# Pair products and their sums in TensorE tiles of 64 rows by 32 columns

**Profile.** How to read it: one execution, slowest core, us unless ns; L and a number is a source line. 1 busy time by engine, 2 the same in 40 slices (tenths; PEclk the granted TensorE clock), 3 DMA queues, 4 the chain that set the end, 5 groups by cost and what they waited for, 6 DMA issues and landing times.

```text
span 433.1 us, 11854 instructions
## 1 busy us (share of the span) xinstructions
PE 414.0 (96%) x5140; PEld 297.0 (69%) x5140; DVE 304.9 (70%) x319; ACT 82.7 (19%) x199; POOL 243.0 (56%) x260
## 2 busy tenths in 40 slices
PE   5579999989999999899999999999999999999997
PEld 3348999656777766677777667777776799965442
DVE  0127777777878898879889998889999888850000
ACT  1232305130030032112000603030005011201222
POOL 5777777777777777777777777777770000000000
PEclk9889999999999999999999999999999999999999
DMA  6897111111112333434334433344342100000000
GB/s 193 302 316 267 28 30 31 26 24 30 28 25 41 77 76 77 81 74 86 75 76 82 88 74 77 78 81 93 79 77 56 35 5 4 3 2 2 0 0 1
DMA packets 64246, 30.35 MB, mean 70 GB/s; under 512 B 50913, under 2 KB 57905, under 8 KB 64194
## 3 DMA queue, kind: packets, MB, share of 16 engines
q1 hardware_dynamic: 55458, 20.14, 18.4%
q0 software_dynamic: 8192, 8.40, 9.9%
q10 hardware_dynamic: 544, 1.05, 0.7%
HBM read 24.32 MB, written 5.25 MB: 68 GB/s over the span
## 4 chain that ended last, share of the span: by engine, by line
PE 90%; DMA 2%; POOL 2%; issue 2%; DVE 2%; ACT 1%; SPq 1%; ACTq 0%; DVEq 0%
PE t_ps L430 51%; PE acc L448 26%; PE t_ps L475 10%; POOL gathered L382 2%; PE tp L401 2%; DMA gathered<-tbl_dram,idx 1%; PE tp L406 1%; DVE prod L535 1%; SPq L335 1%; DMA idx<-ids_dram 1%; ACT xt L570 1%; DMA xt<-squares_dram 1%; PE t_ps L504 0%; DVE b_fold L544 0%; ACT w_eff L570 0%
## 5 line engine op out<-in xcount | busy, mean ns | idle before, releaser
L535 DVE TENSOR_TENSOR prod<-t_ps,xt 128x1024 f32<-128x1024 f32 (+1 forms) x248 | 272.1, 1144 | 73.9 <-PE t_ps L430 69.5
L382 POOL DMA_INDIRECT gathered<-tbl_dram,idx x256 | 242.8, 948 | 81.0 <-issue 76.5
L430 PE MATMUL t_ps<-xt,kres 64*128 64x256 f32 (+1 forms) x2480 | 237.3, 342 | 6.1 <-ACT xt L570 3.8
L430 PEld LDWEIGHTS t_ps<-xt,kres 64*128 64x128 f32 x2480 | 197.7, 188 | 45.4 <-issue 23.8
L448 PE MATMUL acc<-prod,sel 128*32 128x256 f32 (+1 forms) x2480 | 120.7, 339 | 0.0
L448 PEld LDWEIGHTS acc<-prod,sel 128*32 128x32 f32 x2480 | 69.6, 110 | 42.0 <-issue 8.7
L570 ACT ACTIVATE mixed<-xt 64x256 f32<-64x256 f32 (+2 forms) x140 | 55.4, 395 | 33.0 <-DMA xt<-squares_dram 26.0
L570 ACT ACTIVATE pij<-acc 128x256 f32<-128x256 f32 (+1 forms) x20 | 6.8, 341 | 200.9 <-PE acc L448 200.9
L475 PE MATMUL t_ps<-pij,w_eff 128*128 128x512 f32 x64 | 28.0, 595 | 0.0
L535 DVE TENSOR_TENSOR prod<-t_ps,mixed 128x1024 f32<-128x1024 f32 (+1 forms) x20 | 20.1, 1003 | 7.5 <-PE t_ps L430 4.0
L475 PEld LDWEIGHTS t_ps<-pij,w_eff 128*128 128x128 f32 x64 | 12.0, 190 | 14.7 <-issue 14.5
(11 more groups left out here) (13 smaller groups left out, 12.7 us busy)
## 6 DMA issues: line engine op xcount, KB each, us to landing
kres<-kres_dram SPq DMA_DIRECT2D x9, 768.0 KB, 6.2
gathered<-tbl_dram,idx POOLq DMA_INDIRECT x256
squares_dram<-turned SPq DMA_DIRECT2D x128, 32.0 KB
xt<-squares_dram SPq DMA_DIRECT2D x32, 128.0 KB
squares_dram<-turned SPq DMA_DIRECT2D x64, 16.0 KB
xt<-squares_dram SPq DMA_DIRECT2D x16, 64.0 KB
pij<-w_pair_dram ACTq DMA_DIRECT2D x1, 512.0 KB, 4.1
pij<-w_dram ACTq DMA_DIRECT2D x1, 512.0 KB, 5.2
```

The source lines that it names most:

```text
L382: pool.indirect_dma_start(out=gathered[b % GSLOTS][:, t, DIM * half:DIM * (half + 1)], out_offset=None, in_=tables[f], in_offset=bass.Indi ...
L430: mm = pe.matmul(t_ps[:, i % TBUFS, h, s * rows:(s + 1) * rows], kres[64 * h:64 * h + 64, (first + s) * P:(first + s + 1) * P], xt[64 * h: ...
L535: last = nc.vector.tensor_tensor(to[:, :, s:s + at, :], t[:, :, s:s + at, :], factors(i, s, at), ALU.mult)
```

**Timings so far.**

| what | value |
|---|---|
| time, median of 3 runs | 435.34 us (434.84 to 435.65) |
| the profiled execution: its time, its span | 434.91 us, 433.1 us |
| PE, matmuls, busy | 414.0 us, 96% of the span, 5140 instructions |
| PEld, weight loads, busy | 297.0 us, 69%, 5140 instructions |
| DVE busy | 304.9 us, 70% |
| POOL busy | 243.0 us, 56% |
| ACT busy | 82.7 us, 19% |
| chain that ended last | products 51%, sums 26%, tower 10% or more, all on PE |
| products (L430) | 2480 matmul instructions, 237.3 us busy |
| sums (L448) | 2480 matmul instructions, 120.7 us busy |
| one product instruction, median | 376 ns at 256 columns, 272 ns at 128 |

**Computes.**

```python
e = jnp.stack([tbl_0[ids[:, 0]], ..., tbl_31[ids[:, 31]]], axis=1)   # (1024, 32 fields, 64)
rows, cols = np.triu_indices(32, k=1)                                # 496 pairs of fields
p, q = e[:, rows, :], e[:, cols, :]
pij = jnp.einsum('bpe,dpe,bpd->bp', p, kernel, q)                    # kernel (64, 496, 64)
z = pij @ W.T + b                                                    # W (256, 496)
h = jnp.concatenate([z, dense_ctx], axis=1)                          # dense_ctx (1024, 16)
h = jnp.maximum(h @ W_top1 + b_top1, 0.0)                            # (272, 512)
h = jnp.maximum(h @ W_top2 + b_top2, 0.0)                            # (512, 256)
y = h @ W_top3                                                       # (256, 1)
```

**Change tried.** All products and sums in tiles of 64 rows and 32 columns.

A product of 64 rows by 128 columns becomes four of 64 by 32; with both centres that is eight matmuls a step. A sum of 128 rows by 32 columns becomes two of 64 rows by 32, the first leaf's into one bank and the second leaf's into another; a part of a pass that is summed before it is stored has 64 steps, not 32. The bank that the transposes had goes to the sums, and the transposes and weight folds (events) take their turn in the three product buffers. Rows of `pij` are ordered anew, and the loads that fill its free rows follow.

```diff
+COLS = 32
...
-Q_STEPS = 32
+PART_STEPS = 64
...
-    quad = s // 2
-    return P * (quad // 16) + 32 * (2 * (s % 2) + h) + 2 * (quad % 16) + half
-
-
-
-FREE_ROW, FREE_ROWS = 28, DENSE // 4
-assert pij_row(NSTEPS - 1, 0, 1) % 32 == FREE_ROW - 1
+    return P * (2 * (s // PART_STEPS) + half) + COLS * (2 * (s % 2) + h) + s // 2 % COLS
...
+USERS = [(kind, n) for i in range(NM) for kind, n in (
+    [("event", e) for e in EVENTS_BEFORE.get(i, ())] + [("macro", i)]
+    + [("event", e) for e in EVENTS_PRE.get(i, []) + EVENTS_POST.get(i, [])])]
+USE_OF = {user: n for n, user in enumerate(USERS)}
+assert USERS[-TBUFS:] == [("macro", i) for i in range(NM - TBUFS, NM)]
...
-        acc = ctx.enter_context(nc.psum_tensor("acc", [P, 512], F32))
-        tp = ctx.enter_context(nc.psum_tensor("tp", [P, 512], F32))
-
-        banks = [t_ps[:, (NM + i // 2) % TBUFS, i % 2, :] for i in range(2 * TBUFS)]
+        acc = ctx.enter_context(nc.psum_tensor("acc", [P, 2, 512], F32))
+
+        banks = [t_ps[:, (len(USERS) + i // 2) % TBUFS, i % 2, :] for i in range(2 * TBUFS)]
+
+        def buffer(kind, n):
+            return t_ps[:, USE_OF[kind, n] % TBUFS]
...
+            def wait_for_buffer(kind, n):
+                use = USE_OF[kind, n]
+                if use >= TBUFS:
+                    kind, n = USERS[use - TBUFS]
+                    pe.wait_ge(prod_ready if kind == "macro" else tp_stored, n + 1)
+
             def event(e):
                 kind, what = EVENTS[e]
                 for _ in range(WARM_UPS.get(e, 0)):
-                    pe.matmul(acc[:, 0:P], ident[:], ident[:], start=True, stop=True)
-                if e:
-                    pe.wait_ge(tp_stored, e)
+                    pe.matmul(acc[:, 0, 0:P], ident[:], ident[:], start=True, stop=True)
+                wait_for_buffer("event", e)
+                to = buffer("event", e)
                 if kind == "x":
                     for n, b in enumerate(what):
                         pe.wait_ge(block_in[b % GSLOTS], landed(b))
                         for t in range(tiles_in(b)):
-                            at = (n * tiles_in(b) + t) * P
-                            mm = pe.transpose(tp[:, at:at + P], gathered[b % GSLOTS][:, t, :], ident[:])
+                            mm = pe.transpose(to[:, n, P * t:P * (t + 1)], gathered[b % GSLOTS][:, t, :], ident[:])
                 else:
                     if what == 0:
                         pe.wait_ge(w_in, 32)
                     for c in range(2):
-                        mm = pe.matmul(tp[:], wp_sb[:, c, P * what:P * (what + 1)], w1_sb[:, c, :],
+                        mm = pe.matmul(to[:, 0, :], wp_sb[:, c, P * what:P * (what + 1)], w1_sb[:, c, :],
                                        start=(c == 0), stop=(c == 1))
                 mm.then_inc(tp_filled, 1)
...
-                if i >= TBUFS:
-                    pe.wait_ge(prod_ready, i - TBUFS + 1)
+                wait_for_buffer("macro", i)
+                to = buffer("macro", i)
                 for s in range(k):
-                    for h in range(2):
-                        centre = STEPS[first + s][3 + h][0]
-                        mm = pe.matmul(t_ps[:, i % TBUFS, h, s * rows:(s + 1) * rows],
-                                       kres[64 * h:64 * h + 64, (first + s) * P:(first + s + 1) * P],
-                                       xt[64 * h:64 * h + 64, centre // 2, XT_AT[p]:XT_AT[p] + rows],
-                                       start=True, stop=True)
+                    for c in range(0, P, COLS):
+                        for h in range(2):
+                            centre = STEPS[first + s][3 + h][0]
+                            at = (first + s) * P + c
+                            mm = pe.matmul(to[c:c + COLS, h, s * rows:(s + 1) * rows],
+                                           kres[64 * h:64 * h + 64, at:at + COLS],
+                                           xt[64 * h:64 * h + 64, centre // 2, XT_AT[p]:XT_AT[p] + rows],
+                                           start=True, stop=True)
                 mm.then_inc(t_ready, 1)
...
             def sum_over_e(g):
-                p, q = quarter_of(GROUPS[g][0])
+                p, part = part_of(GROUPS[g][0])
                 rows = PASS_ROWS[p]
-                if g and quarter_of(GROUPS[g - 1][0]) != (p, q):
-                    pe.wait_ge(pij_ready, p * QUARTERS + q)
+                if g and part_of(GROUPS[g - 1][0]) != (p, part):
+                    pe.wait_ge(pij_ready, p * QUARTERS + 2 * part)
                 pe.wait_ge(prod_ready, GROUPS[g][-1] + 1)
                 for i in GROUPS[g]:
                     _, first, k = MACROS[i]
                     for s in range(k):
-                        c = (first + s) // 2 % 16
+                        c = (first + s) // 2 % COLS
                         for h in range(2):
-                            col = 2 * ((first + s) % 2) + h
-                            mm = pe.matmul(acc[32 * col:32 * col + 32, 0:rows], sel[:, 30 - 2 * c:62 - 2 * c],
-                                           prod[:, i % PRODS, h, s * rows:(s + 1) * rows],
-                                           start=(c == 0), stop=(c == 15 or first + s >= NSTEPS - 2))
+                            col = COLS * (2 * ((first + s) % 2) + h)
+                            for half in range(2):
+                                side = slice(64 * half, 64 * half + 64)
+                                mm = pe.matmul(acc[col:col + COLS, half, 0:rows], sel[side, COLS - 1 - c:2 * COLS - 1 - c],
+                                               prod[side, i % PRODS, h, s * rows:(s + 1) * rows],
+                                               start=(c == 0), stop=(c == COLS - 1 or first + s >= NSTEPS - 2))
                 mm.then_inc(summed, 1)
...
-                         for x in (prod[:, i % PRODS, :, :], t_ps[:, i % TBUFS, :, :]))
+                         for x in (prod[:, i % PRODS, :, :], buffer("macro", i)))
...
-                                tp[:, 0:k * PASS_ROWS[p]].rearrange("p (k n) -> p k n", k=k))
+                                buffer("event", e)[:, 0:k, 0:PASS_ROWS[p]])
                 else:
-                    last = copy(w_eff[:, what, :], tp[:])
+                    last = copy(w_eff[:, what, :], buffer("event", e)[:, 0, :])
...
             def store_pij(g):
-                p, q = quarter_of(GROUPS[g][0])
+                p, part = part_of(GROUPS[g][0])
                 act.wait_ge(summed, g + 1)
-                copy(pij[:, q, PASS_AT[p]:PASS_AT[p] + PASS_ROWS[p]], acc[:, 0:PASS_ROWS[p]]).then_inc(pij_ready, 1)
+                copy(pij[:, 2 * part:2 * part + 2, PASS_AT[p]:PASS_AT[p] + PASS_ROWS[p]], acc[:, :, 0:PASS_ROWS[p]],
+                     ).then_inc(pij_ready, 2)
...
-    sel = np.zeros((P, 62), np.float32)
-    sel[0:64, 30] = 1.0
-    sel[64:128, 31] = 1.0
+    sel = np.zeros((P, 2 * COLS - 1), np.float32)
+    sel[:, COLS - 1] = 1.0
```

More of the change, by code:

```diff
@@ L66, with part_of @@
 PRODS = 8
+COLS = 32
 QUARTERS = 4
-Q_STEPS = 32
+PART_STEPS = 64
 GROUP = 4
 LAG = TBUFS
-def quarter_of(i):
+def part_of(i):
     p, s, _ = MACROS[i]
-    return p, s // Q_STEPS
+    return p, s // PART_STEPS
 def groups():
     out = []
-    for _, members in itertools.groupby(range(NM), quarter_of):
+    for _, members in itertools.groupby(range(NM), part_of):
         members = list(members)
@@ L94 @@
 GROUP_OF = {i: g for g, members in enumerate(GROUPS) for i in members}
-QUARTER_END = [g for g, members in enumerate(GROUPS)
-               if g + 1 == len(GROUPS) or quarter_of(members[0]) != quarter_of(GROUPS[g + 1][0])]
+PART_END = [g for g, members in enumerate(GROUPS)
+            if g + 1 == len(GROUPS) or part_of(members[0]) != part_of(GROUPS[g + 1][0])]
 SUMS_BEHIND = {members[-1] + LAG: g for g, members in enumerate(GROUPS) if members[-1] + LAG < NM}
@@ L103, in pij_row @@
 def pij_row(s, h, half):
-    quad = s // 2
-    return P * (quad // 16) + 32 * (2 * (s % 2) + h) + 2 * (quad % 16) + half
-FREE_ROW, FREE_ROWS = 28, DENSE // 4
-assert pij_row(NSTEPS - 1, 0, 1) % 32 == FREE_ROW - 1
+    return P * (2 * (s // PART_STEPS) + half) + COLS * (2 * (s % 2) + h) + s // 2 % COLS
+FREE_ROW, FREE_ROWS = 30, DENSE // 4
+assert pij_row(NSTEPS - 1, 0, 1) % 32 == FREE_ROW - 1 and 2 * (32 - FREE_ROW) == FREE_ROWS
 NB = NPASS * BLOCKS
@@ L254, in build @@
         ident = sb("ident", [P, P])
-        sel = sb("sel", [P, 62])
+        sel = sb("sel", [P, 2 * COLS - 1])
         idx = sb("idx", [P, BATCH // P, FIELDS], I32)
@@ L304, in load_k, with free_rows @@
                 sp.dma_start(kres[:, a * P:b * P], kres_in[:, a * P:b * P]).then_inc(k_in[c], 16)
-            def free_rows(x, g):
-                return x[32 * g + FREE_ROW:32 * g + 32, QUARTERS - 1, :]
+            def free_rows(x, g, cols):
+                return x[32 * g + FREE_ROW:32 * g + 32, QUARTERS - 2:, cols]
             ids_at = ids.rearrange("(t p) f -> p t f", p=P)
@@ L326, in _ @@
```

(10 more changed lines are left out.)

**Effect.** Run time went up by 21.3%.

The changed kernel takes 527.85 us (526.13 to 531.1, 4 runs) where the kernel before takes 435.5 us (434.84 to 435.73): 1.213 times as long, 95% interval 1.207 to 1.220, 92 us slower.

What follows compares the result with a forecast made beforehand. TensorE was taken to bound the kernel where the change acts. Savings of 12 us (256-row groups) and 4 us (last pass), less 1.3 us for transposes: 435.3 - 16 + 1.3 = about 420.5 us, range 408 to 450.

Steps and rivals of the forecast that it cites:

- A group is 24 turns of the array, and about 0.4 us of it is lost at changes of tile shape: TensorE, 256-row group: 5.52 us, of which 24 turns of 213 ns take 5.12 us; 0.40 us lost mostly between products and sums.
- the 0.27 us that were counted: 256-row passes: each of 46 groups was to get 0.27 us shorter with one tile shape, 12 us in all.
- 0.5 us were counted: Last pass, 128 rows: each of 8 groups was to get 0.5 us shorter with one tile shape.
- 12 us were forecast: Gain of the 256-row passes: 46 groups at 0.27 us each.
- The last pass gains 4 us: Last pass, 128 rows: 8 groups, each 0.5 us shorter, were to save 4 us.
- The first pass, which was to give little: First pass: it waits for gathers, so it was to gain little; no size given.
- Three times the instructions fit, since four loads and four matmuls begin within 0.04 us: TensorE: it can take three times the instructions, judged from a burst of four loads and four matmuls within 0.04 us.
- The other side: TensorE can't take three times the instructions: 31 ns a pair, kernel about 545 us; slower by over 0.2%, chance 0.35.
- The price of transposes in product buffers, 1 to 2 us: First two passes: transposes that hold a product buffer were to cost 1 to 2 us.

**Why the prediction was wrong.**

The change splits each product of 64 rows by 128 columns into four tiles and each sum into two, so that eight run at once. It was forecast to bring the kernel from 435.3 to 420.5 us, and it took 527.85 us. Some words first: a group is four macros' products and four macros' sums, a pair is one weight load with its matmul, a block is 256 instructions (128 pairs), and a turn is the time in which the tiles that run side by side take in their columns once (213 ns at 256 columns, 107 ns at 128; an estimate from the 104 ns that 128 more columns add to a product instruction, taken as two cycles of 2.4 GHz a column).

**The main cause.** TensorE waits for its own instructions. They come in blocks of 16 KB, 256 instructions, and while it waits for them a block comes every 3.7 us. The change takes the program from 40 blocks to 118. In the last pass of the changed kernel TensorE uses up a block in 2.0 us and then stands still for 1.6 to 1.8 us. It goes on 1.2 to 1.6 us after a block has landed, at each of 22 stops. 3.75 us for 128 pairs is 29 ns a pair, whatever the columns. The time of a 128-row group in the last pass follows the blocks that it needs, once it needs more than one: 5.68 us for one block (before), 5.77 and 5.63 us for 1.5 blocks (products alone put back to wide tiles; half of the tiles left out), 9.16 us for 2.5 blocks (products alone split), and 10.8 us for three (the change). With the products alone put back to wide tiles (60 blocks) the kernel took 443.1 us. With half of the tiles left out but as many turns of the array (60 blocks) it took 425.0 us; against that run the changed kernel's passes lose 77.0 us in the two passes of 128 rows and 27.7 us in the three of 256. Why only one block is fetched at a time wasn't tried. A longer program alone, with the old tiles, wasn't shown to stop TensorE either: that kernel was padded with waits that were too slow for it.

**A group is 24 turns of the array, and about 0.4 us of it is lost at changes of tile shape: held.** A 256-row group of the changed kernel without a stop takes 5.25 us against 5.52 us, so 0.27 us come back, the 0.27 us that were counted. With half of the tiles left out a 256-row group takes 5.18 us, 0.34 us less than before, and a 128-row group without a stop 5.24 us, 0.42 us less than before, where 0.5 us were counted. The 256-row passes of that run gained 11.5 us, where 12 us were forecast, but the sum agrees in part by luck: 46 groups at 0.34 us are 15.6 us, and gathers on GpSimd at 1.25 us each, which the forecast did not count for these passes, stand in that run's chain of waits for 21% of the span (2% before). The Trainium skill, "TensorEngine Tiling (Array Packing)", section "Key Properties", says that a change of tiling mode drains the engine, and the traces agree to the extent of these 0.27 to 0.42 us a group.

**The last pass gains 4 us: failed.** Its columns are half as many, so it uses up instructions twice as fast as a 256-row pass. It grew from 44.0 to 83.6 us. Even at half the instructions (1.5 blocks a group) it gained 0.4 us, since 1.5 blocks take 5.6 us and the group took 5.68 us before. The first pass, which was to give little, grew from 55.8 to 94.0 us for the same reason.

**Three times the instructions fit, since four loads and four matmuls begin within 0.04 us: this is the step that failed.** The reading of the burst was right as far as it goes: a block, once there, runs at 2.0 us / 128 = 16 ns a pair, about twice the best steady pace that the forecast had seen. But a burst shows what TensorE can start, and says nothing of how its program is brought in, and that takes 29 ns a pair. The page of before had that row: 40 packets of instructions, 0.66 MB. The forecast didn't read it. It shows the size of a block; the shortest time between two was 4.2 us before, so the limit of 3.7 us wasn't yet to be seen, only that nothing faster was shown.

**The other side, that a steady pace of 31 ns a pair binds and the kernel takes 545 us, chance 0.35: close in number.** The pace was 29 ns and the time 527.85 us. The forecast took its pace from the sums of 128 rows in the kernel before, and there column work set it: 64 pairs, four at a time, are 16 turns of 107 ns, 1.71 us, with the changeover 1.88 us, and blocks of instructions came only every 5.6 us (median of that pass). In the changed kernel a pair takes 16 ns within a block, and the fetch sets the 29 ns. That both come to about 30 ns a pair is a coincidence, so the number was near for another reason than the one that was given.

**The price of transposes in product buffers, 1 to 2 us: not told apart.** With half of the tiles left out the first pass took 57.0 us, with wide products 61.0 us, against 55.8 us before. Both hold transposes in product buffers, and both stop there for instructions as well (up to 1.6 us in the one, 1.3 us in the other).

**What to carry to other kernels.**

Splitting a matmul into smaller tiles keeps the columns but multiplies the instructions, and an engine's program has a pace of its own. Before splitting, take the stage with the fewest columns, divide its pairs of load and matmul by 128, and set that number of blocks, at 3.75 us each, beside the stage's time. Stops called "issue" that come back after every 256 instructions of one engine, with one packet of the instruction queue each, are this limit. Its milder form shows no clear stop: the 256-row groups went at 5.8 us, 1.5 blocks, with stops of 0.04 to 0.3 us. It is a limit by stage: with half of the tiles (60 blocks) the passes of 256 columns gained 11.5 us and those of 128 columns lost 0.8 us; with all of them (118 blocks) the first lost 16.2 us and the second 77.8 us.

**What the runs showed of the hardware that was not expected.**

- The program of TensorE arrived at 16 KB per 3.7 us, 4.4 GB/s, while one packet was under way for about 1.1 us, in a stretch with next to no other traffic. The packet began 1.05 to 1.7 us after a burst began, and the next burst 1.2 to 1.6 us after the packet's end.
- Eight tiles at once, of products and of sums mixed, gave 128 pairs of 128 columns in 2.0 us, 16 ns each. Sixteen turns of 107 ns would be 1.71 us, so they run side by side with little loss.
- An added instruction of TensorE that holds two waits on a semaphore that was reached long ago made the kernel about 95 ns longer, with what the matmuls lost beside it: they no longer ran side by side, and the granted clock was 0.63 in the mean.
